# Probabilities times context as f16 high and low parts, in pairs of rows, with the k biases on ScalarE

**Profile.** How to read it: one execution, slowest core, us unless ns; L and a number is a source line. 1 busy time by engine, 2 the same in 40 slices (tenths; PEclk the granted TensorE clock), 3 DMA queues, 4 the chain that set the end, 5 groups by cost and what they waited for, 6 DMA issues and landing times.

```text
span 775.3 us, 16266 instructions
## 1 busy us (share of the span) xinstructions
PE 641.7 (83%) x6211; PEld 521.5 (67%) x6211; DVE 424.9 (55%) x1100; ACT 289.0 (37%) x798; POOL 292.7 (38%) x279
## 2 busy tenths in 40 slices
PE   6976788999999988999999999998873198888830
PEld 4865557777877877877887887786753187766730
DVE  1273673664775766676676676575654133333325
ACT  1133563345346336336337337336040033333310
POOL 3124495212214313413413413203103467777760
PEclk9786556999999999999999999999997599999975
DMA  7986994995001101100100100100001289999968
GB/s 201 298 228 163 257 219 116 323 339 177 1 2 56 35 3 39 51 3 35 55 3 35 56 2 35 36 2 34 34 2 50 89 220 299 292 289 293 297 105 261
DMA packets 99131, 97.61 MB, mean 126 GB/s; under 512 B 26382, under 2 KB 92992, under 8 KB 99056
## 3 DMA queue, kind: packets, MB, share of 16 engines
q1 hardware_dynamic: 86160, 78.21, 34.5%
q0 software_dynamic: 12288, 17.95, 10.7%
q10 hardware_dynamic: 608, 0.42, 0.2%
HBM read 62.32 MB, written 35.19 MB: 126 GB/s over the span
## 4 chain that ended last, share of the span: by engine, by line
PE 54%; DVE 15%; issue 10%; DMA 8%; POOL 5%; ACT 5%; SPq 1%; POOLq 0%; DVEq 0%; PEldq 0%; ACTq 0%
PE bank L1140 7%; PE bank L1142 6%; PE bank L1141 6%; DMA expert_sums<-Wh,etok 5%; PE bank L1206 5%; PE bank L1195 4%; PE bank L1159 4%; POOL expert_sums L543 4%; PE bank L1174 4%; PE bank L1243 3%; PE bank L1188 3%; PE bank L1187 1%; PE bank L1129 1%; DVE qspace L822 1%; PE bank L1117 1%
## 5 line engine op out<-in xcount | busy, mean ns | idle before, releaser
L543 POOL DMA_INDIRECT expert_sums<-Wh,etok x64 | 98.9, 1545 | 39.0 <-issue 20.5
L486 POOL DMA_INDIRECT expert_rows<-h,slot x64 | 62.6, 978 | 85.3 <-DVE slot L919 68.2
L1140 PE MATMUL bank<-space,Wh 128*128 128x128 f16 x512 | 88.4, 220 | 3.6 <-DVE space L865 1.5
L607 ACT ACTIVATE pr<-bank,nmax 128x257 f32<-128x257 f32 x128 | 61.1, 477 | 80.1 <-DVE nmax L828 78.9
L1141 PE MATMUL bank<-space,Wh 128*128 128x128 f16 x512 | 88.2, 219 | 0.0
L1142 PE MATMUL bank<-space,Wl 128*128 128x128 f16 x512 | 88.2, 219 | 0.0
L469 POOL TENSOR_TENSOR Cr<-C,Ct 128x192 f32<-128x192 f32 x64 | 39.6, 642 | 113.9 <-PE bank L1206 113.6
L1206 PE MATMUL bank<-Cr,pT 128*128 128x64 f32 x512 | 78.4, 280 | 5.0 <-DVE On L838 4.4
L1206 PEld LDWEIGHTS bank<-Cr,pT 128*128 128x128 f32 x512 | 74.4, 210 | 6.9 <-issue 6.1
L828 DVE TENSOR_REDUCE nmax<-bank 128x1 f32<-128x257 f32 x128 | 53.5, 419 | 46.1 <-PE bank L1188 43.9
L615 ACT COPY pT<-bank 128x256 f32<-128x256 f32 x128 | 47.4, 371 | 68.1 <-PE bank L1195 66.8
(11 more groups left out here) (176 smaller groups left out, 1372.9 us busy)
## 6 DMA issues: line engine op xcount, KB each, us to landing
ring<-L_ffn_gate_up_proj_dram SPq DMA_DIRECT2D x64, 192.0 KB, 4.0
expert_rows<-h SPq DMA_DIRECT2D x8, 1284.0 KB, 16.0
Wh<-expert_rows SPq DMA_DIRECT2D x64, 160.5 KB, 4.9
ring<-L_ffn_down_proj_dram SPq DMA_DIRECT2D x64, 96.0 KB, 4.9
expert_sums<-h SPq DMA_DIRECT2D x4, 1152.0 KB, 13.1
Wl<-expert_sums SPq DMA_DIRECT2D x16, 256.0 KB, 5.9
C<-ctx_dram SPq DMA_DIRECT2D x24, 128.0 KB, 3.7
space<-L_xattn_Wo_dram SPq DMA_DIRECT2D x8, 256.0 KB, 4.6
```

The costliest lines, as they stand in the source:

```text
L486: e.indirect_dma_start(XE[:, :], bass.IndirectOffsetOnAxis(ap=slot[:, k:k + 1], axis=0), h3[:, :], None, bounds_check=E * CAP - 1, oob_is_ ...
L543: e.indirect_dma_start(Y[n % NY][:, :], bass.IndirectOffsetOnAxis(ap=etok[:, n % 4:n % 4 + 1], axis=0), ye[:, n % 4], None, bounds_check=Y ...
L607: e.activation(pr[:, s, :], bank[r % 2][:, 0:NL], ACT.Exp, bias=nmax[:, s:s + 1], accum_out=rsum[:, s:s + 1]).then_inc(expd, 1)
L1140: e.matmul(dst, ah, bh, start=first and n == 0, stop=False)
```

**Old kernel.**

- median of 3 runs: 785.91 us (782.45 to 787.54)
- the profiled execution, its time: 777.08 us
- its span: 775.3 us
- mean granted TensorE clock: 0.906 of full speed
- TensorE busy (matmul): 641.7 us, 83%
- VectorE busy: 424.9 us, 55%
- ScalarE busy: 289.0 us, 37%
- GpSimd busy: 292.7 us, 38%
- chain that ended last: PE 54%, DVE 15%, issue 10%, DMA 8%, POOL 5%, ACT 5%

**Reference program.**

```python
# cross attention, B=32 sequences of S=32 tokens, L=257 context rows of D_C=64, H=16 heads
kv_rope = kv_c * cos[None] + _rotate_half(kv_c) * sin[None]
scores = jnp.einsum('bshr,bhlr->bhsl', q_r, k_r)      # q_r, k_r from folded weights
attn = jax.nn.softmax(scores, axis=-1)
ctx_c = jnp.einsum('bhsl,bld->bhsd', attn, kv_rope)   # the product that the change acts on
ctx_lat = jnp.einsum('bhsd,hkd->bshk', ctx_c, w_kc_kv)
x = x + ctx_lat.reshape(b, s, H * K) @ Wo.T
# self attention, HEAD_DIM=128
q = _mxfp4_matmul(x, wq_codes, wq_scales) + bq
k = _mxfp4_matmul(x, wk_codes, wk_scales) + bk        # the bias that moves
v = _mxfp4_matmul(x, wv_codes, wv_scales) + bv
scores = jnp.einsum('bqhd,bkhd->bhqk', q, k) / jnp.sqrt(jnp.float32(HEAD_DIM))
```

**Patch.** For each sequence GpSimd now also writes the context as an f16 high part and an f16 low part (Crs). The probabilities of two rows are transposed in a group, into all 512 columns of bank 2; ScalarE copies them as the f16 high part (pTh), VectorE subtracts that from bank 2 into the f16 low part (pTl). A row's product becomes three f16 products for each of its two halves of the context: high by high, high by low, low by high. The transposes of a pair stand in the step 2 behind its second row's scores, its products 2 steps behind the transposes. The body has 22 steps instead of 21, and some items stand in other steps. The bias of k is applied by ScalarE, one instruction a head, instead of by VectorE, one instruction for four heads.

```diff
--- before.py
+++ after.py
@@ -32,8 +32,8 @@
 XSPLIT = ["kt1", "kt2", "kt3", "qa", "qb", "kt0"]
 XNEXT = ("hT", "qa", "qb", "kt0")
 
-X_AT = {2: ["kt1"], 6: ["kt2"], 7: ["cT0"], 10: ["kt3"], 11: ["cT1"], 15: ["cT2", "hT"], 16: ["qa"], 18: ["qb"],
-        19: ["cT3", "kt0"], 20: ["out"]}
+X_AT = {2: ["kt1"], 6: ["kt2"], 9: ["cT0"], 10: ["kt3"], 13: ["cT1"], 17: ["cT2", "hT"], 18: ["qa"], 19: ["qb"],
+        20: ["cT3", "kt0"], 21: ["out"]}
 
 SS = ["wo", "hT", "q0", "q1", "q2", "q3", "k0", "rT", "k1", "k2", "log", "k3", "sc", "v0", "pos", "v1", "v2", "v3",
       "pv0", "pv1", "pv2", "pv3"]
@@ -41,9 +41,10 @@
 
 BEHIND = {0: ["wo0"], 1: ["wo1"], 2: ["wo2"], 3: ["hT", "wo3"], 4: ["q0"], 5: ["q1"], 6: ["q2", "q3"], 7: ["k0", "rT"],
           8: ["k1", "k2", "log"], 9: ["k3"], 10: ["sc"], 11: ["v0", "pos"], 12: ["v1"], 13: ["v2"], 14: ["v3"],
-          15: ["pv0"], 16: ["pv1"], 17: ["pv2"], 18: ["pv3"]}
+          16: ["pv0"], 17: ["pv1"], 19: ["pv2"], 20: ["pv3"]}
 WS = 16.0
-STEPS = ROWS + 5
+STEPS = ROWS + 6
+PAIRS = ROWS // 2
 
 PARTS = 16
 FOLD_PARTS = (0, 0, 2, 3)
@@ -120,7 +121,9 @@
         q2 = [qspace[:, n * (BT * HP * S // 2):(n + 1) * (BT * HP * S // 2)].bitcast(f16).rearrange("p (b c s) -> p b c s", b=BT, c=HP)
               for n in range(2)]
         pr = sb("pr", [P, 2 * RB, NL])
-        pT = sb("pT", [P, 2, 2, P])
+        pTh = sb("pTh", [P, 2, 2, 2, P], f16)
+        pTl = sb("pTl", [P, 2, 2, 2, P], f16)
+        Crs = sb("Crs", [P, BT, 2, 2, DC], f16)
         nmax = sb("nmax", [P, 2 * RB])
         rsum = sb("rsum", [P, 2 * RB])
         rinv = sb("rinv", [P, 2 * RB])
@@ -234,6 +237,7 @@
         xf = [sem("x_filled0"), sem("x_filled1")]
         xd = [sem("x_drained0"), sem("x_drained1")]
         x_high = sem("x_high")
+        c_split, pt_high = sem("c_split"), sem("pt_high")
         x_link, r_link, n_link, sT_ready, h1_ready, rope_link, roped, scored, maxed, expd, transposed, pt_ready, summed, last_ready, on_ready = (
             sem(n) for n in ("x_link", "r_link", "n_link", "sT_ready", "h1_ready", "rope_link", "roped", "scored", "maxed", "expd", "transposed",
                              "pt_ready", "summed", "last_ready", "on_ready"))
@@ -362,7 +366,7 @@
             for u in range(3, 6):
                 load_part(u)
 
-            e.wait_ge(roped, 2 * BT)
+            e.wait_ge(roped, 3 * BT)
             load_context(1)
             for u in range(6, PARTS):
                 load_part(u)
@@ -389,7 +393,7 @@
                 load_expert(n, n)
             for i in range(2, T):
 
-                e.wait_ge(roped, i * (2 * BT))
+                e.wait_ge(roped, i * (3 * BT))
                 load_context(i)
                 if i == 2:
                     e.wait_ge(iotas, 2)
@@ -465,13 +469,16 @@
                 if not isinstance(i, int) or i > 0:
                     e.wait_ge(summed, i * ROWS + (RB * (b + 1) - ROWS))
                     e.wait_ge(last_ready, i * BT + (b + 1 - BT))
+                e.tensor_tensor(Crs[:, b, :, 0], C[:, b, 0:2], Ct[:, b, 0:2], ALU.add).then_inc(roped, 1)
                 for d in range(2):
                     e.tensor_tensor(Cr[:, b, :, d, :], C[:, b], Ct[:, b], ALU.add).then_inc(roped, 1)
+                e.wait_ge(roped, i * (3 * BT) + 3 * b + 2)
+                e.tensor_tensor(Crs[:, b, :, 1], Cr[:, b, 0:2, 0, :], Crs[:, b, :, 0], ALU.subtract).then_inc(c_split, 1)
 
             def last_rows(i, b):
 
                 e.wait_ge(expd, i * ROWS + RB * (b + 1))
-                e.wait_ge(roped, i * (2 * BT) + 2 * b + 2)
+                e.wait_ge(roped, i * (3 * BT) + 3 * b + 3)
 
                 wait_pos(e, xf, xpos(f"cT{(b - 2) % BT}", i if b >= 2 else i - 1))
                 e.tensor_tensor(On[:, b % 2], Cr[:, b, 2, 0, :].unsqueeze(1).to_broadcast([P, RB, DC]),
@@ -607,12 +614,12 @@
                 e.activation(pr[:, s, :], bank[r % 2][:, 0:NL], ACT.Exp, bias=nmax[:, s:s + 1],
                              accum_out=rsum[:, s:s + 1]).then_inc(expd, 1)
 
-            def copy_row(i, r):
-                e.wait_ge(transposed, i * ROWS + r + 1)
-
-                if r >= 2:
-                    e.wait_ge(summed, i * ROWS + r - 1)
-                e.copy(pT[:, r % 2], bank[2][:, 0:2 * P].rearrange("p (c t) -> p c t", c=2)).then_inc(pt_ready, 1)
+            def copy_pair(i, k):
+                e.wait_ge(transposed, i * PAIRS + k + 1)
+
+                if k >= 2:
+                    e.wait_ge(summed, i * ROWS + 2 * k - 2)
+                e.copy(pTh[:, k % 2], bank[2][:, :].rearrange("p (n c t) -> p n c t", n=2, c=2)).then_inc(pt_high, 1)
 
             def s_use(name, j):
                 bk_, need = spos(name, j)
@@ -623,6 +630,11 @@
                 elif name == "hT":
                     e.wait_ge(sf[bk_], need)
                     e.copy(h2h, src[:, 0:D].rearrange("p (c t) -> p c t", c=DCH)).then_inc(s_high, 1)
+                elif name[0] == "k":
+                    e.wait_ge(sf[bk_], need)
+                    for h in range(4 * int(name[1]), 4 * int(name[1]) + 4):
+                        ins = e.activation(kS[:, h, :], src[:, P * (h % 4):P * (h % 4) + P], ACT.Identity, bias=bqk[:, 1, h:h + 1], scale=1.0 / WS)
+                    ins.then_inc(sd[bk_], 1)
                 elif name[0] == "v":
                     e.wait_ge(sf[bk_], need)
                     e.mul(V[:, 512 * int(name[1]):512 * int(name[1]) + 512], src[:, :], 1.0 / WS).then_inc(sd[bk_], 1)
@@ -656,8 +668,8 @@
 
                 for r in range(STEPS):
                     if i is not None:
-                        if 2 <= r <= ROWS + 1:
-                            copy_row(i, r - 2)
+                        if r % 2 and 3 <= r <= ROWS + 1:
+                            copy_pair(i, r // 2 - 1)
                         if r < ROWS:
                             exp_row(i, r)
                         for name in X_AT.get(r, ()):
@@ -827,6 +839,13 @@
                 s = r % (2 * RB)
                 e.tensor_reduce(nmax[:, s:s + 1], bank[r % 2][:, 0:NL], AX.X, ALU.max, negate=True).then_inc(maxed, 1)
 
+            def pt_low(i, k):
+                e.wait_ge(pt_high, i * PAIRS + k + 1)
+                if k >= 2:
+                    e.wait_ge(summed, i * ROWS + 2 * k - 2)
+                e.tensor_tensor(pTl[:, k % 2], bank[2][:, :].rearrange("p (n c t) -> p n c t", n=2, c=2), pTh[:, k % 2],
+                                ALU.subtract).then_inc(pt_ready, 1)
+
             def normalise(i, b):
 
                 e.wait_ge(summed, i * ROWS + RB * (b + 1))
@@ -859,11 +878,11 @@
             def s_use(name, j):
                 bk_, need = spos(name, j)
                 src = SBANK[bk_]
-                if name[0] in "qk":
+                if name[0] == "q":
                     e.wait_ge(sf[bk_], need)
-                    g, w = int(name[1]), int(name[0] == "k")
-                    e.scalar_tensor_tensor((qS, kS)[w][:, 4 * g:4 * g + 4, :], src[:, :].rearrange("p (h t) -> p h t", h=4), 1.0 / WS,
-                                           bqk[:, w, 4 * g:4 * g + 4].unsqueeze(2).to_broadcast([P, 4, P]), ALU.mult, ALU.add).then_inc(sd[bk_], 1)
+                    g = int(name[1])
+                    e.scalar_tensor_tensor(qS[:, 4 * g:4 * g + 4, :], src[:, :].rearrange("p (h t) -> p h t", h=4), 1.0 / WS,
+                                           bqk[:, 0, 4 * g:4 * g + 4].unsqueeze(2).to_broadcast([P, 4, P]), ALU.mult, ALU.add).then_inc(sd[bk_], 1)
                 elif name == "sc":
                     e.wait_ge(sf[bk_], need)
                     s3 = src[:, :].rearrange("p (h t) -> p h t", h=H)
@@ -959,7 +978,9 @@
                     if i is not None:
                         if r < ROWS:
                             max_row(i, r)
-                        if r % RB == 2 and r > RB:
+                        if r % 2 and 3 <= r <= ROWS + 1:
+                            pt_low(i, r // 2 - 1)
+                        if r % RB == 3 and r > RB:
                             normalise(i, r // RB - 1)
                         for name in X_AT.get(r, ()):
                             if name in XSPLIT and name not in XNEXT:
@@ -1187,23 +1208,28 @@
                 e.matmul(bank[r % 2][:, 0:NL], Q, KTh[:, b % 2, 0:NL], start=True, stop=False)
                 e.matmul(bank[r % 2][:, 0:NL], Q[q:q + DC], KTl[q:q + DC, b % 2, 0:NL], start=False, stop=True).then_inc(scored, 1)
 
-            def transpose_row(i, r):
-                e.wait_ge(expd, i * ROWS + r + 1)
-
-                e.wait_ge(pt_ready, i * ROWS + r)
-                for c in range(2):
-                    ins = e.transpose(bank[2][:, c * P:(c + 1) * P], pr[:, r % (2 * RB), c * P:(c + 1) * P], ident[:, :])
+            def transpose_pair(i, k):
+                e.wait_ge(expd, i * ROWS + 2 * k + 2)
+
+                e.wait_ge(pt_ready, i * PAIRS + k)
+                for n in range(2):
+                    for c in range(2):
+                        o = 2 * P * n + P * c
```

(17 more changed lines are left out.)

**Forecast.** TensorE was taken to bound the kernel, as far as VectorE keeps up. Cheaper products gain 22 us over seven tiles; with 5 us off for new gaps about 18 us remain, giving 768 us, range 757 to 781.

**Effect.** New time over old: 1.046, so slower.

The change makes the kernel slower: 820.63 us (812.04 to 834.97, 10 runs) against 782.76 us (775.91 to 796.22, 10 runs) for the kernel before, a ratio of 1.046 with a 95% interval of 1.041 to 1.051. The ratio leaves out the executions over 1.5% above the fastest of the same kernel, so it is not quite the quotient of the two medians. Forecast were 768 us.

A forecast was written before the change was run, and what follows sets the result against it.

The forecast's parts named there:

- TensorE sets the pace, so its time shortens the kernel: Cross/self attention stage: TensorE busy 57.10 of 60 us, so time removed there shortens the kernel, as far as VectorE keeps up.
- The size of the products: A row's products on TensorE: six f16 products take about 0.19 us instead of 0.39, gaining 3.2 us a tile.
- VectorE stays well under TensorE: VectorE per tile: subtractions add 5.5 us, k biases leave with 2.8, net 2.7 us more, still well under TensorE.
- 0.7 us a tile for new gaps: Deduction for VectorE's queue sitting behind TensorE and ScalarE every second step, and one more step a tile; 5 us in all.
- Nothing was counted for the first tile, because weight preparation bounds it: First tile: weight preparation on the other engines bounds, so no gain counted; 22 us come from the seven tiles behind.
- The k biases on ScalarE: ScalarE per tile: takes about 4 us of k biases in sixteen short instructions, while wider copies save 1.3 us.
- The prediction's case against itself: Transposes, ScalarE copy, VectorE subtraction delay row maxima and bank drains over 4 us a tile; kernel 795 us; slower given 0.07.

**Why the prediction was wrong.**

The main cause of the slowdown is the low-part subtraction on VectorE, with its place between ScalarE's copy and TensorE. Without it (and the two of six products that use it) the changed kernel takes 789.69 us in place of 820.63, its loop 26.8 us less of the 38.2 that it had gained. With the f16 split alone on the old steps, no pairs and the k biases left on VectorE, the kernel is 4.2% slower (2.8 to 5.7), about as slow as with the whole change (4.6%). The first tile of the loop shows it most plainly. With the subtraction it takes 66.7 us (the whole change) and 66.8 us (the split alone). Without it, it takes 56.1 us in the kernel before, and 57.1 and 58.5 us in the changed kernel with f16 and with f32 products. The gain that was to pay for it is nil: the TensorE time that the products free was worth nothing in the kernel before.

Point by point (a tile is the stretch from its first score product to the next tile's; the five middle tiles are those behind the first two):

- **"TensorE sets the pace, so its time shortens the kernel": wrong, and the first step to fail.** It was read from a busy share of 57.1 of 60 us. With one of the two f32 products left out of the kernel before, 3.1 us a tile less for TensorE and nothing else changed, it took 783.87 us against 785.48. Most of it came back, as longer waits (14.9 us in five tiles became 23.2, above all for ScalarE's copies of the self attention's v) and as a mean clock of 0.66 over 5 us at the end of a tile. Every engine goes through the steps in order and each waits for the others, so TensorE was full without being the limit.
- **The size of the products: right.** Forecast were 0.19 us a row, measured 0.175, in place of 0.39. That is 3.4 us a tile of TensorE time, as in the sum.
- **"VectorE stays well under TensorE": true of its busy time, and no argument.** VectorE is busy for 67% of the five middle tiles before (198.4 of 294.5 us) and after (209.5 of 314.1); it got 2.2 us a tile more work, 2.7 had been forecast. But the subtraction has to stand behind ScalarE's copy, and VectorE waits for that copy with its own queue held: 23.6 us idle in front of forty subtractions, 4.7 us a tile. Row maxima and bank drains stand behind it.
- **"0.7 us a tile for new gaps": the term that was mis-sized by most.** TensorE's waits go from 3.0 to 8.6 us a tile, 5.6 us more. The clock adds to it: in the trace TensorE's clock stands at half for 20.5 us of the five tiles after and for 3.4 us before, and half of such a time is lost where TensorE is busy: about 2.0 us a tile in place of 0.3. With 3.4 us of products taken away this gives +3.9 us; measured were 3.9. The lengthening shows in the last steps of a tile, from the scores of row 15 to the next tile: 20.9 us in place of 16.8. With the subtraction left out they still take 19.6 us, so part of this is the new schedule's.
- **Nothing was counted for the first tile, because weight preparation bounds it: wrong.** It went from 56.1 to 66.7 us, and to 57.1 with the subtraction left out. There the engines wait in a ring: VectorE waits 9.3 us for ScalarE's copies, and ScalarE 22.8 us for weight parts scaled by VectorE, where it was 12.0 before and 17.0 with the subtraction left out. VectorE's and ScalarE's timelines of the changed kernel show one turn (L779 scales a weight part, L569 casts it, L622 copies the probabilities, L846 subtracts):

```profile
88.28 1.61 DVE L779 SCALAR_TENSOR_TENSOR space<-space 128x1024 f32<-128x1024 f32 x1
...
91.94 0.69 DVE L846 TENSOR_TENSOR pTl<-bank,pTh 128x512 f16<-128x512 f32 x1 [1.39 <-ACT pTh L622]
92.55 2.49 DVE L779 SCALAR_TENSOR_TENSOR space<-space 128x1024 f32<-128x1024 f32 x1
```
```profile
89.92 1.05 ACT L569 CAST Wh<-space 128x1024 f16<-128x1024 f32 x1 [1.81 <-DVE space L779]
...
91.34 0.57 ACT L622 CAST pTh<-bank 128x512 f16<-128x512 f32 x1
...
95.07 1.04 ACT L569 CAST Wh<-space 128x1024 f16<-128x1024 f32 x1 [2.70 <-DVE space L779]
```

  VectorE idles 1.39 us until ScalarE has copied, ScalarE idles 1.81 and 2.70 us until VectorE has scaled the next part, and the next scaling stands behind the subtraction.
- **The k biases on ScalarE: sized about right (4 us forecast, 4.6 us a tile measured), and not the cause.** With them back on VectorE the changed kernel took 827.42 us in place of 820.63, no faster.
- **The prediction's case against itself named the right chain** (transposes, ScalarE's copy and VectorE's subtraction make row maxima and drains late), but gave it over 4 us a tile and 795 us, and only as the unlikely case.
- **Half clock was not in the sum at all.** After a wait of 2.46 us for v TensorE got a mean clock of 0.60 over the next 3.86 us. The Trainium skill, "TensorE: Matmul & The Clock Gate", section "HAM oscillation — how this bites in real kernels", tells of a loop whose matmuls wait for data in each turn and start each burst at half clock. This trace agrees in part: of the four tiles with that wait of 2.46 us, three got half clock within 1 us of its end and one did not.

The pairing is a second loss, and the two don't add up. With f32 products in pairs at the new steps, the k biases on ScalarE and no subtraction, the kernel took 816.85 us, 4.7% more than before; but its four runs reach from 802.32 to 824.61 us, and the profiled one is the fastest, with a loop 16.0 us longer than before. By the loops of the profiled executions the subtraction is the larger loss: 34.7 us for the f16 split alone, 16.0 us for the pairs alone, 38.2 us for both. With f16 high-part products in that same schedule, without the subtraction, the kernel took 789.69 us. Whether cheaper products help there is open: the medians say 27 us, the two profiled loops (424.5 and 419.9 us) 4.6. What makes three of the four paired f32 runs lose the rest, and how much of the loss is the new steps and how much the pairs, stays open too.

**What to carry to other kernels.**

A full engine in a kernel whose engines march in step is not the limit until a run shows it: take part of its work out and time that, before paying for a cheaper form of it on another engine. Work added to an in-order queue costs what stands behind its wait, not its own duration; look at the step in which it lands and at what the next engines need from that queue. And where moving three operations of 1.1 us together by one step makes the kernel 5% slower (864.56 us in place of 820.63 here), price a new schedule by the waits that it makes in its tightest step, not by sums of busy time.

**What the runs showed of the hardware beyond that.**

- In the kernel before, TensorE kept full clock behind each wait of 1.6 us for the queries. With one product less a row, with waits of 0.6 us twice ahead of the same wait, half clock came behind it in four of five tiles (a mean clock of 0.66 over 5 us). With less work on TensorE its later work was slower.
- The first scores of the loop, behind almost the same loads and weight folding in all kernels, started between 80.1 and 94.3 us. Single profiled spans of this program can't be compared to 1%. Tiles in the middle of the loop repeat more closely: four of the five in the kernel before took 58.4 us.
